# Padding moved behind the weight loads, word fetches moved ahead of a down product, and four smaller moves in an attention-and-experts kernel

## The chip, the cores and the metric

The kernel runs on one core of a Trainium2 chip. A core has five engines with instruction streams of their own: TensorE (PE; its weight loads are listed as PEld), VectorE (DVE), ScalarE (ACT), GpSimd (POOL) and SyncE (SP, which here only issues DMAs). They meet through semaphores. The metric is the device time of one execution in microseconds, lower is better.

## The reference

One transformer layer over x of 4 batches, 512 tokens and 256 features, in float32:

```python
x = x + attention(layernorm(x))       # q, k, v by 256x256 matrices, causal softmax
h = layernorm(x)
shared = swiglu(h, wg_s, wu_s, wd_s) * 0.1          # hidden width 256
affinity = sigmoid(h @ centroids.T)                  # 16 experts
_, top = top_k(affinity + gate_bias, 2)
weights = the two affinities / (their sum + 1e-9)
routed = sum over the two: weight * swiglu(h, wg[e], wu[e], wd[e])   # hidden width 128
x = x + shared + routed
```

with swiglu(x, wg, wu, wd) = (silu(x @ wg) * (x @ wu)) @ wd.

## The kernel before

Every product in float32 is made of three products of rounded parts: `split3` multiplies lo by hi, hi by lo and hi by hi (lines 279 to 281). So each weight and each operand is split in two, `..._hi` by a copy on ScalarE and `..._lo` by a subtraction on VectorE or, for the expert weights, on GpSimd.

**First stage.** Wq and Wk are transposed on TensorE (with the identity `ident`) and multiplied together into one matrix `a`. GpSimd writes the constants (`ident`, masks, index rows), then the padding tile, and computes 1/sqrt of the variances with `rsqrt`.

**Batches 0 to 3** go through one after the other (`over_batches`): queries and values, then four row blocks of scores, exponentials, transposes and products with v. During batch b the routing of batch b-1 is done: logits, choice of two experts, ranks in the experts' lists, slots. Its rows, with a result number and a weight at the end of each, are sent by GpSimd with 8 indirect DMAs to lists in DRAM, `expert_rows`, one list per expert. `rows_free` tells ScalarE and VectorE that the row buffer may be written again.

**Weights.** 18 sets (2 halves of the shared expert, 16 experts) of three 128 KB loads each go through a ring of four raw buffers (`load_weights` on SyncE). ScalarE makes the hi part at fixed places of its order of work (`weights_hi`), GpSimd the lo part (`weights_lo`), which frees the raw buffer (`w_lo_done`). So a late load holds up everything that ScalarE has queued behind it. The order of every engine is written out by hand.

**Padding.** Each list begins with one tile of 128 padding rows. SyncE writes all 16 from one tile in SBUF with a single DMA of 2 MB (line 346), after the seventh set of weights and ahead of the eighth. The tile is a part of the buffer `rows` that no load of weights touches, so row copies wait for the DMA's end (`filled`). Behind all the weights SyncE stores the transposed rows of batches 0 and 1 (`keep_x2T`, line 333); ScalarE waits for the first store (`kept`) in batch 2 before it overwrites that tile.

**Shared expert and table.** After batch 3 the shared expert runs for batches in the order 2, 0, 1, 3 (`gate`, `up`, `shared_down`).
**Routed tiles.** 47 tiles of 128 rows are loaded into a ring of eight (line 357), transposed, multiplied and scattered by GpSimd (line 508). Then the last batch's shared expert, and the final adds.

`stay_awake(to, n)` issues n matmuls of 512 columns whose result nobody reads (line 1100); the text calls them fillers.

Of the kernel before, what the change touches and what calls it, by code (L numbers as in the profile page):

```python
# [26 lines left out]
def block_causal_attention_and_moe(  # L27
# [37 lines left out]
    with ctx:  # L65
        def sb(name, shape, dt=F32):
            return ctx.enter_context(nc.sbuf_tensor(name, shape, dt))

        def sem(name):
            return ctx.enter_context(nc.semaphore(name))  # L70
# [6 lines left out]
        padding = rows[:, 0, BT - 1, :]  # L77
# [132 lines left out]
        consts = sem("consts"); table_consts_done = sem("table_consts_done")  # L210
# [94 lines left out]
        def _(sp):  # L305
# [37 lines left out]
            for n in range(3, 7):  # L343
                load_weights(n)
# [3 lines left out]
            for n in range(7, WEIGHTS):  # L348
                load_weights(n)
# [32 lines left out]
        def _(pool):  # L382
# [3 lines left out]
            def step(ins):  # L386

                done[0] += 1
                ins.then_inc(c_step, 1)
                pool.wait_ge(c_step, done[0])  # L390

            def make_padding(rows_):

                step(g.memset(rows_, 0.0))
                step(g.iota(rows_[:, D:D + 1].bitcast(U32), pattern=[[0, 1]], base=RESULTS, channel_multiplier=1))
# [3 lines left out]
                                 pattern=[[-1, P]], channel_multiplier=1))  # L399
            step(g.memset(minus_half[:], -0.5))  # L400
# [9 lines left out]
            make_padding(padding)  # L410
            step(g.iota(lane_u[:], pattern=[[0, 1]], base=0, channel_multiplier=1))
# [24 lines left out]
            def rsqrt(nth, tiles, mean_var, plus_eps, rs, mv_ready, added, ready):  # L436

                n = tiles.stop - tiles.start
                pool.wait_ge(mv_ready, nth + 1)
                g.tensor_scalar(plus_eps[:, tiles], mean_var[:, tiles, 1], LN_EPS, None, ALU.add).then_inc(added, 1)  # L440
                pool.wait_ge(added, nth + 1)
                g.tensor_tensor(rs[:, tiles], plus_eps[:, tiles], minus_half[:, 0:n], ALU.pow).then_inc(ready, 1)

# [6 lines left out]
            def name_rows(b):  # L450

                pool.wait_ge(filled, 16)
                pool.wait_ge(w_lo_done, WEIGHTS)
                pool.wait_ge(weights_done, b + 1)
                g.tensor_copy(rows_of[b][:, :, :, D].bitcast(U32), result_row[:]).then_inc(rows_named, 1)
                g.tensor_copy(rows_of[b][:, :, :, D + 1], weight[:]).then_inc(rows_named, 1)
                pool.wait_ge(rows_named, 3 * b + 2)

                g.tensor_scalar(result_row[:], result_row[:], float(2 * BT * P), None, ALU.add).then_inc(rows_named, 1)
# [16 lines left out]
            def input_rsqrt(b):  # L476
                rsqrt(b, slice(STAT_TILES[b].start, STAT_TILES[b].stop), mv1, veps1, rstd1, ln1_mv, ln1_ve, ln1_rstd)

            input_rsqrt(0)
# [9 lines left out]
            def batch(b, first, last):  # L489
                weights_lo(*LOWS[b])  # L490
                if b > 1:
                    name_rows(b - 2)
                    send_rows(b - 2)
                rsqrt(b, slice(0, BT), mv2, veps2, rstd2, ln2_mv, ln2_ve, ln2_rstd)
                if b > 1:
                    free_rows(b - 2)
# [16 lines left out]
        def _(act):  # L513
# [41 lines left out]
            def copy_rows(b, choices=range(2)):  # L555
                act.wait_ge(filled, 16)
                act.wait_ge(w_lo_done, WEIGHTS)
                if b < B - 1:
                    act.wait_ge(rows_free, b + 1)
                else:  # L560
                    act.wait_ge(pe_o, BT * B)
                act.wait_ge(ln2_done, BT * (b + 1))
                for c in choices:
                    a.activation(rows_of[b][:, c, :, 0:D], x2_of[b][:], ACT.Copy).then_inc(rows_copied, 1)
# [95 lines left out]
            for n in range(2):  # L660
                act.wait_ge(wT_done, n + 1)
                a.activation(wqkT[:, n].rearrange("p c n -> p (c n)"), bank[:, n, :], ACT.Copy).then_inc(wT_copied, 1)
# [62 lines left out]
        def _(dve):  # L725
# [44 lines left out]
            input_shift(0)  # L770
            dve.wait_ge(wv_done, 1)
# [200 lines left out]
            shared_hidden(0, 0)  # L972
            transposed(B - 1, a_x2T, d_x2T, x2T_lo, x2T_hi, 6, None, 0)
            take_ranks(B - 2, 3)
            place(B - 2)
            shared_hidden(0, 1)
# [44 lines left out]
            sums = bank[:, 4, 0:2 * EXPERT_TILES + WORDS]  # L1021
            v.tensor_copy(tile_at[:], sums[0:1, 0:EXPERT_TILES]).then_inc(tiles_done, 1)
            v.tensor_scalar(repeated[:], sums[:, EXPERT_TILES:2 * EXPERT_TILES], lane[:, 0:1], float(RESULTS),
                            ALU.is_gt, ALU.mult).then_inc(repeats_done, 1)
            v.tensor_copy(word[:], sums[0:1, 2 * EXPERT_TILES:]).then_inc(words_done, 1)
# [41 lines left out]
        def _(pe):  # L1067
# [7 lines left out]
            pe.wait_ge(consts, 1)  # L1075
# [18 lines left out]
            ins.then_inc(a_done, 1)  # L1094
            pe.wait_ge(wv_done, 2)
# [174 lines left out]
            pe.wait_ge(d_o, BT * B)  # L1270
            rank(last - 1, bank[:, 3])
# [13 lines left out]
            for half in range(HALVES):  # L1285
                gate(2, half)
                up(2, half)
            pe.wait_ge(ranks_read, 2 * B)
            shared_down(1)
# [4 lines left out]
                      start=True, stop=True).then_inc(table_sums, 1)  # L1294

# [14 lines left out]
            stay_awake(4, 6)  # L1310
# [75 lines left out]
```

## Time and profile before

| | |
|---|---|
| runs of before | 246.01, 247.91, 248.02 us; median 247.91 |
| the profiled execution | 247.98 us, of which the span is 246.2 us |
| mean granted TensorE clock | 0.938 |
| busy: PE, DVE, ACT, POOL | 81%, 63%, 59%, 53% of the span |

The span runs from the first to the last instruction; all times in rows are from its start. A row of the order in time gives start, duration, engine, line, operation, output and input, and in brackets how long the engine had stood idle before it and what ended that.

### The profile page before, as it was taken

The page shows a single profiled execution, that of the slowest core. Times are in us where ns is not written, and L with a number is a line of the kernel's source. Part 1 is how long each engine was busy: PE and PEld are TensorE (multiplying, and loading weights), DVE is VectorE, ACT ScalarE, POOL GpSimd, SP SyncE. Part 2 cuts the span into 40 slices and gives each one's busy share as a digit, 9 for nine tenths or more (in the row PEclk, how much of TensorE's full clock was granted, in tenths as well). Part 3 has the DMA queues.
Part 4 walks back from the last instruction along what each step waited for, and adds up shares of the span by engine and source line. Part 5 has one row for each costly group of instructions (what it writes and reads, how often), then busy time and mean ns, then how long its engine had stood idle before and what let it go on. Part 6 is the DMA issues. An engine that isn't in the chain of part 4 may idle for free.

```text
span 246.2 us, 4977 instructions
## 1 busy us (share of the span) xinstructions
PE 199.8 (81%) x1343; PEld 174.6 (71%) x1343; DVE 155.0 (63%) x585; ACT 145.5 (59%) x360; POOL 129.8 (53%) x156
## 2 busy tenths in 40 slices
PE   0697849987978999896989648999999999988700
PEld 0595737875767878684668546999999999976700
DVE  2187436273998599758499713766767666742875
ACT  2676835679577738565773201788888878873100
POOL 6469928226936722732377820176776767673000
PEclk9999986999999999999799977999999999999765
DMA  6986994403601700374032224466655554101996
GB/s 217 343 228 187 254 277 150 123 27 105 234 0 46 278 23 3 109 227 178 23 109 87 86 88 131 112 185 188 196 190 180 142 146 139 64 3 37 357 385 244
DMA packets 32042, 37.55 MB, mean 152 GB/s; under 512 B 3964, under 2 KB 28432, under 8 KB 31504
## 3 DMA queue, kind: packets, MB, share of 16 engines
q1 hardware_dynamic: 25760, 24.61, 34.5%
q0 software_dynamic: 3792, 8.43, 9.4%
q10 hardware_dynamic: 2464, 4.19, 5.0%
q8 instruction: 12, 0.20, 0.3%
q14 instruction: 14, 0.11, 0.1%
HBM read 22.49 MB, written 16.70 MB: 159 GB/s over the span
## 4 chain that ended last, share of the span: by engine, by line
PE 32%; DVE 17%; issue 14%; DMA 13%; POOL 12%; ACT 7%; SPq 3%; POOLq 0%; ACTq 0%; DVEq 0%
PE bank L279 9%; PE bank L280 8%; PE bank L281 8%; POOL expert_out L508 7%; DMA both<-expert_out 4%; DMA rows<-in_L_ffn_wd_dram 3%; POOL w_lo L447 3%; DMA expert_out<-y_sb,dest 3%; DMA w_raw<-in_L_ffn_wd_s_dram 3%; DVE pT L760 2%; PE bank L1100 2%; SPq L325 2%; PE bank L1316 2%; ACT w_hi L519 1%; DVE res L1063 1%
## 5 line engine op out<-in xcount | busy, mean ns | idle before, releaser
L508 POOL DMA_INDIRECT expert_out<-y_sb,dest x47 | 46.2, 984 | 35.0 <-issue 18.4
L760 DVE TENSOR_TENSOR gT_lo<-bank,gT_hi 128x256 fp32r<-128x256 f32 x47 | 19.9, 424 | 20.4 <-ACT gT_hi L697 20.2
L279 PE MATMUL bank<-w_hi,gT_lo 128*128 x94 | 30.3, 322 | 0.0
L468 POOL DMA_INDIRECT expert_rows<-rows,slot_u x24 | 24.1, 1002 | 11.7 <-issue 10.5
L281 PE MATMUL bank<-w_hi,gT_hi 128*128 x94 | 26.7, 284 | 0.0
L280 PE MATMUL bank<-w_lo,gT_hi 128*128 x94 | 26.5, 282 | 0.0
L697 ACT ACTIVATE gT_hi<-bank 128x256 fp32r<-128x256 f32 x47 | 17.5, 375 | 14.8 <-PE bank L1316 14.8
L711 ACT ACTIVATE y_sb<-bank,gate 128x256 f32<-128x256 f32 x47 | 22.3, 475 | 2.1 <-PE bank L281 0.7
L447 POOL TENSOR_TENSOR w_lo<-w_raw,w_hi 128x768 fp32r<-128x768 f32 x10 | 18.2, 1833 | 8.9 <-ACT w_hi L519 8.9
L447 POOL TENSOR_TENSOR w_lo<-rows,w_hi 128x768 fp32r<-128x768 f32 x8 | 14.6, 1837 | 11.8 <-ACT w_hi L519 11.8
L701 ACT ACTIVATE sg<-bank 128x128 f32<-128x128 f32 x47 | 13.0, 277 | 9.6 <-PE bank L281 9.6
L1316 PE MATMUL bank<-ident,ring 128*128 128x128 f32 x94 | 17.8, 273 | 0.8 <-DVE gT_lo L760 0.8
L279 PEld LDWEIGHTS bank<-w_hi,gT_lo 128*128 128x128 f32 x94 | 18.0, 191 | 0.2
L280 PEld LDWEIGHTS bank<-w_lo,gT_hi 128*128 128x128 f32 x94 | 18.0, 191 | 0.0
L760 DVE TENSOR_TENSOR pT<-bank,pT 128x512 fp32r<-128x512 f32 (+3 forms) x16 | 7.8, 488 | 15.9 <-ACT pT L613 15.9
L281 PEld LDWEIGHTS bank<-w_hi,gT_hi 128*128 128x128 f32 x94 | 17.6, 188 | 0.0
L279 PE MATMUL bank<-w_hi,hT_lo 128*128 x47 | 17.2, 365 | 0.4 <-DVE hT_lo L760 0.4
L279 PE MATMUL bank<-v_both,pT 128*128 128x256 f32 x40 | 13.2, 329 | 4.0 <-DVE pT L760 4.0
L1042 DVE TENSOR_TENSOR h<-sg,bank 128x128 f32<-128x128 f32 x47 | 13.2, 281 | 1.8 <-ACT sg L701 1.6
L760 DVE TENSOR_TENSOR hT_lo<-bank,hT_hi 128x128 fp32r<-128x128 f32 x47 | 13.4, 284 | 0.8 <-ACT hT_hi L705 0.7
L606 ACT ACTIVATE probs<-bank,nbias 128x512 f32<-128x512 f32 (+3 forms) x16 | 8.4, 524 | 9.0 <-DVE nbias L908 9.0
L1340 PE MATMUL bank<-ident,h 128*128 128x128 f32 x47 | 12.9, 275 | 0.8 <-DVE hT_lo L760 0.8
(224 smaller groups left out, 688.7 us busy)
## 6 DMA issues: line engine op xcount, KB each, us to landing
ring<-expert_rows SPq DMA_DIRECT2D x47, 129.0 KB, 2.7
both<-expert_out SPq DMA_DIRECT2D x8, 512.0 KB, 5.9
expert_rows<-rows SPq DMA_DIRECT2D x1, 2064.0 KB, 11.1
res<-in_L_attn_x_dram SPq DMA_DIRECT2D x4, 512.0 KB, 5.7
x2T_kept<-x2T SPq DMA_DIRECT2D x2, 1024.0 KB, 4.2
out_dram<-res ACTq DMA_DIRECT2D x8, 256.0 KB, 5.4
rows<-in_L_ffn_wg_dram SPq DMA_DIRECT2D x8, 128.0 KB, 2.6
rows<-in_L_ffn_wu_dram SPq DMA_DIRECT2D x8, 128.0 KB, 2.5
```

The costliest lines, as they stand in the source:

```text
L279: pe.matmul(acc, lo, rhi, start=first, stop=False)
L280: pe.matmul(acc, hi, rlo, start=False, stop=False)
L281: return pe.matmul(acc, hi, rhi, start=False, stop=last)
L447: g.tensor_tensor(w_lo[:, slot_of(n), :], raw[RAW[n]], w_hi[:, slot_of(n), :].bitcast(F32), ALU.subtract).then_inc(w_lo_done, 1)
L468: g.indirect_dma_start(expert_rows, bass.IndirectOffsetOnAxis(slot_u[:, b // (B - 1), c, t:t + 1], 0), rows_of[b][:, c, t, :], None).then_ ...
L508: g.indirect_dma_start(expert_out, bass.IndirectOffsetOnAxis(dest[:, k:k + 1], 0), y_sb[:, k, :], None, bounds_check=RESULTS - 1, oob_is_e ...
L697: a.activation(gT_hi[:, j % 4, :], bank[:, j % 2, 0:D], ACT.Copy).then_inc(a_t, 1)
L701: a.activation(sg[:, j % 2, :], bank[:, 2 + j % 2, 0:I], ACT.Silu).then_inc(a_silu, 1)
L711: a.activation(y_sb[:, k, :], bank[:, 6 + j % 2, 0:D], ACT.Copy, scale=gate[:, k:k + 1]).then_inc(a_y, 1)
L760: return v.tensor_tensor(dst, src, hi.bitcast(F32), ALU.subtract)
L1042: v.tensor_tensor(h[:, j % 2, :], sg[:, j % 2, :], bank[:, 2 + j % 2, I:2 * I], ALU.mult).then_inc(d_h, 1)
L1316: ins = pe.transpose(bank[:, j % 2, c * P:(c + 1) * P], ring[:, k, c * P:(c + 1) * P], ident[:])
```

## The change

- The padding tile gets a buffer of its own. Its DMA goes behind all weight loads, and GpSimd's naming and ScalarE's copying of rows no longer wait for it.
- TensorE's first transposes wait for `ident` alone and no longer for all constants; the wait for the others comes behind the product `a`. GpSimd computes batch 0's 1/sqrt ahead of most of its constants, and the two copies of the transposed Wq and Wk go from ScalarE to VectorE.
- In batch 2 GpSimd frees the row buffer ahead of its 1/sqrt. In batch 3 the order stays.
- After batch 3 VectorE takes the third batch's ranks and slots (`take_ranks(B - 2, 3)`, `place(B - 2)`) ahead of the transposed rows and the shared hidden product. TensorE gets eight fillers ahead of that batch's ranks.
- The table's matmul goes ahead of `shared_down(1)`, the words are the first of the three copies of its result, and the fillers ahead of the routed tiles are three and no longer six, behind waits for the other two copies.

```diff
--- before
+++ after
@@ -74,7 +74,7 @@
         cen_raw = rows[:, 1].rearrange("p t r -> p (t r)")[0:E, 0:D]
-        padding = rows[:, 0, BT - 1, :]
+        padding = sb("padding", [P, ROW])[:]
         w_hi = sb("w_hi", [P, E + HALVES, WE], F32R)
@@ -340,13 +340,11 @@
             sp.wait_ge(cenT, 1)
-            for n in range(3, 7):
+            for n in range(3, WEIGHTS):
                 load_weights(n)
                          padding.unsqueeze(1).broadcast_to([P, E, ROW])).then_inc(filled, 16)
-            for n in range(7, WEIGHTS):
-                load_weights(n)
             keep_x2T(0)
@@ -397,6 +395,7 @@
                                  pattern=[[-1, P]], channel_multiplier=1))
+            pool.sem_inc(ident_done, 1)
             step(g.memset(minus_half[:], -0.5))
@@ -408,6 +407,18 @@
             make_padding(padding)
+            def rsqrt(nth, tiles, mean_var, plus_eps, rs, mv_ready, added, ready):
+
+                n = tiles.stop - tiles.start
+                pool.wait_ge(mv_ready, nth + 1)
+                g.tensor_scalar(plus_eps[:, tiles], mean_var[:, tiles, 1], LN_EPS, None, ALU.add).then_inc(added, 1)
+                pool.wait_ge(added, nth + 1)
+                g.tensor_tensor(rs[:, tiles], plus_eps[:, tiles], minus_half[:, 0:n], ALU.pow).then_inc(ready, 1)
+
+            def input_rsqrt(b):
+                rsqrt(b, slice(STAT_TILES[b].start, STAT_TILES[b].stop), mv1, veps1, rstd1, ln1_mv, ln1_ve, ln1_rstd)
+
+            input_rsqrt(0)
             step(g.iota(lane_u[:], pattern=[[0, 1]], base=0, channel_multiplier=1))
@@ -449,7 +452,6 @@
-                pool.wait_ge(filled, 16)
                 pool.wait_ge(w_lo_done, WEIGHTS)
@@ -473,10 +475,6 @@
             pool.sem_inc(rows_free, 1)
-            def input_rsqrt(b):
-                rsqrt(b, slice(STAT_TILES[b].start, STAT_TILES[b].stop), mv1, veps1, rstd1, ln1_mv, ln1_ve, ln1_rstd)
-
-            input_rsqrt(0)
             table_consts()
@@ -491,8 +489,10 @@
                     send_rows(b - 2)
+                if b > 1 and not last:
+                    free_rows(b - 2)
                 rsqrt(b, slice(0, BT), mv2, veps2, rstd2, ln2_mv, ln2_ve, ln2_rstd)
-                if b > 1:
+                if last:
                     free_rows(b - 2)
@@ -553,7 +553,6 @@
             def copy_rows(b, choices=range(2)):
-                act.wait_ge(filled, 16)
                 act.wait_ge(w_lo_done, WEIGHTS)
@@ -657,9 +656,6 @@
             a.activation(wv_hi[:], wv_raw, ACT.Copy).then_inc(wv_done, 1)
-            for n in range(2):
-                act.wait_ge(wT_done, n + 1)
-                a.activation(wqkT[:, n].rearrange("p c n -> p (c n)"), bank[:, n, :], ACT.Copy).then_inc(wT_copied, 1)
             transposed(0, pe_xT, a_xT, xT_hi, 6, None, 0)
@@ -768,6 +764,9 @@
             input_shift(0)
+            for n in range(2):
+                dve.wait_ge(wT_done, n + 1)
+                v.tensor_copy(wqkT[:, n].rearrange("p c n -> p (c n)"), bank[:, n, :]).then_inc(wT_copied, 1)
             dve.wait_ge(wv_done, 1)
@@ -969,10 +968,10 @@
             weigh(B - 2)
-            shared_hidden(0, 0)
-            transposed(B - 1, a_x2T, d_x2T, x2T_lo, x2T_hi, 6, None, 0)
             take_ranks(B - 2, 3)
             place(B - 2)
+            transposed(B - 1, a_x2T, d_x2T, x2T_lo, x2T_hi, 6, None, 0)
+            shared_hidden(0, 0)
             shared_hidden(0, 1)
@@ -1019,10 +1018,10 @@
             sums = bank[:, 4, 0:2 * EXPERT_TILES + WORDS]
+            v.tensor_copy(word[:], sums[0:1, 2 * EXPERT_TILES:]).then_inc(words_done, 1)
             v.tensor_copy(tile_at[:], sums[0:1, 0:EXPERT_TILES]).then_inc(tiles_done, 1)
                             ALU.is_gt, ALU.mult).then_inc(repeats_done, 1)
-            v.tensor_copy(word[:], sums[0:1, 2 * EXPERT_TILES:]).then_inc(words_done, 1)
             for half in range(HALVES):
@@ -1072,7 +1071,7 @@
             pe.wait_ge(ld_wqk, 32)
-            pe.wait_ge(consts, 1)
+            pe.wait_ge(ident_done, 1)
             for n in range(2):
@@ -1092,6 +1091,7 @@
             ins.then_inc(a_done, 1)
+            pe.wait_ge(consts, 1)
             pe.wait_ge(wv_done, 2)
@@ -1268,6 +1268,7 @@
             pe.wait_ge(d_o, BT * B)
+            stay_awake(2, 8)
             rank(last - 1, bank[:, 3])
@@ -1285,13 +1286,13 @@
                 up(2, half)
-            pe.wait_ge(ranks_read, 2 * B)
-            shared_down(1)
             pe.wait_ge(table_consts_done, 1)
                       start=True, stop=True).then_inc(table_sums, 1)
+            pe.wait_ge(ranks_read, 2 * B)
+            shared_down(1)
@@ -1307,7 +1308,9 @@
             shared_down(2)
-            stay_awake(4, 6)
+            pe.wait_ge(repeats_done, 1)
+            pe.wait_ge(tiles_done, 1)
+            stay_awake(4, 3)
```

## Rows read from the trace of the kernel before

**Rows 1.** Windows: busy time of each engine, granted clock, DMA; the routed tiles.

```profile
152.00:226.00 74.00, 72.06 (x586) 70.21 (x585) 46.27 (x236) 57.44 (x190) 46.24 (x47) 1.00 0.44 129
```

**Rows 2.** Order in time, ScalarE, batch 0.

```profile
34.56 0.84 ACT L519 ACTIVATE w_hi<-rows 128x768 fp32r<-128x768 f32 x1 [3.32 <-DMA rows<-in_L_ffn_wd_dram]
...
37.01 0.84 ACT L519 ACTIVATE w_hi<-w_raw 128x768 fp32r<-128x768 f32 x1 [0.98 <-DMA w_raw<-in_L_ffn_wd_dram]
```

**Rows 3.** Order in time, TensorE, end of batch 0.

```profile
35.80 0.47 PE L1213 MATMUL bank<-ident,probs 128*128 128x128 f32 x1 [3.15 <-ACT probs L606]
...
41.96 0.58 PE L279 MATMUL bank<-xT,a_lo 128*128 128x512 f32 x1
```

**Rows 4.** Windows, end of batch 0.

```profile
37.00:38.00 1.00, 1.00 (x7) 1.00 (x7) 0.07 (x1) 0.99 (x2) 0.36 (x2) 0.50 0.22 66
```

**Rows 5.** Order in time, from the table to the routed tiles.

```profile
139.41 0.20 DVE L1022 CAST tile_at<-bank 1x48 uint32<-1x48 f32 x1 [1.71 <-PE bank L1293]
...
145.01 0.55 PE L279 MATMUL bank<-w_hi,pT 128*128 128x256 f32 x1 [5.64 <-issue]
...
145.17 0.90 SPq L357 DMA_DIRECT2D ring<-expert_rows  x2
...
150.27 1.84 PE L1100 MATMUL bank<-before_b,ones_b 128*128 128x512 bf16 x6
```

**Rows 6.** TensorE sequencer by line: ns min/median/max, first and last start us.

```profile
L1299 PEldq TENSOR_LOAD <-word x12: 294/307/487, 139.9 to 144.6; - x12
...
L1314 PEldq EVENT_SEMAPHORE  x46: 51/51/51, 148.5 to 214.8; - x46
```

**Rows 7.** DMA issues at 22.41, 24.11, 62.74: KB, us to landing.

```profile
expert_rows<-rows SPq DMA_DIRECT2D x1, 2064.0 KB, 11.1
...
rows<-in_L_ffn_wg_dram SPq DMA_DIRECT2D x1, 128.0 KB, 9.4
...
x2T_kept<-x2T SPq DMA_DIRECT2D x1, 1024.0 KB, 4.5
```

**Rows 8.** Order in time, SyncE issuing DMAs.

```profile
24.11 1.13 SPq L325 DMA_DIRECT2D rows<-in_L_ffn_wg_dram  x1
...
62.74 0.43 SPq L333 DMA_DIRECT2D x2T_kept<-x2T  x1
```

**Rows 9.** Order in time, VectorE, batches 0 and 1.

```profile
40.16 0.68 DVE L760 TENSOR_TENSOR xT<-bank,xT 128x512 fp32r<-128x512 f32 x1
...
46.35 0.15 DVE L756 SCALAR_TENSOR_TENSOR shift<-mv,rstd 128x4 f32<-128x4 f32 x1
```

**Rows 10.** Order in time, GpSimd, batch 0.

```profile
43.60 1.04 POOL L442 TENSOR_TENSOR rstd<-veps,minus_half 128x4 f32<-128x4 f32 x1
```

**Rows 11.** Order in time, ScalarE, batch 2.

```profile
77.04 0.59 ACT L526 ACTIVATE x2T<-bank 128x512 fp32r<-128x512 f32 x1
```

**Rows 12.** Order in time, first stage.

```profile
5.69 0.38 DVE L737 BATCH_NORM_AGGREGATE mv<-picked 128x2 f32<-128x6 f32 x4
...
6.44 0.11 POOL L423 MEMSET ones_e<- 128x16 f32 x1
```

**Rows 13.** Order in time, from batch 2 to batch 3.

```profile
90.66 2.01 ACT L564 ACTIVATE rows<-x 128x1024 f32<-128x1024 f32 x2 [3.58 <-POOLq L473]
...
93.18 1.29 DVE L760 TENSOR_TENSOR qT<-bank,qT 128x512 fp32r<-128x512 f32 x2 [0.18 <-ACT qT L585]
```

**Rows 14.** Order in time, after batch 3, VectorE and GpSimd.

```profile
116.13 0.17 DVE L840 TENSOR_TENSOR weight<-taff,tsum 128x8 f32<-128x8 f32 x1
...
118.55 0.21 DVE L827 TENSOR_TENSOR biased<-bank,list_at 128x64 f32<-128x64 f32 x1
...
120.48 1.11 POOL L468 DMA_INDIRECT expert_rows<-rows,slot_u  x1 [3.36 <-issue]
```

**Rows 15.** Order in time, TensorE, after batch 3.

```profile
115.31 0.20 PE L1155 MATMUL bank<-hot_b,before_b 128*128 128x80 bf16 x1 [1.99 <-DVE hot_b L822]
```

**Rows 16.** Windows, after batch 3.

```profile
118.00:120.00 2.00, 2.00 (x6) 1.11 (x6) 1.90 (x8) 1.98 (x2) 0.00 (x0) 0.50 0.00 0
```

More of the change, by code:

```diff
@@ L209, in block_causal_attention_and_moe @@
         c_step = sem("c_step")
-        consts = sem("consts"); table_consts_done = sem("table_consts_done")
+        consts = sem("consts"); ident_done = sem("ident_done"); table_consts_done = sem("table_consts_done")
         w_hi_done = sem("w_hi_done"); w_lo_done = sem("w_lo_done")
@@ L434, in table_consts @@
                 ins.then_inc(table_consts_done, 1)
[L436 to L442, printed above, removed]
             def weights_lo(*nth):
```

## Prediction

> **What bounds the kernel now.** I read the profile in this order: busy time by stage, the chain of waits, then each engine's instructions in order of time around the places that the diff touches.
>
> From 152 us to 226 us TensorE is busy for 72.06 of 74 us at the full clock [rows 1]. The change removes nothing from the 47 routed tiles there, nor from the final adds behind them, so whatever it gains must bring the start of that stretch forward. Two places ahead of it hold most of the slack. In batch 0 ScalarE stands twice for expert weights that are still on their way, 3.32 us and 0.98 us [rows 2]; TensorE waits 3.15 us for ScalarE's exponentials there [rows 3] and afterwards runs at a granted clock of 0.50, the lower of its two levels, 1.2 GHz [rows 4]. And between the shared expert and the first routed tile TensorE stands for 5.64 us [rows 5] while its sequencer fetches twelve words [rows 6].
>
> The weights were late because of what stood ahead of them. The 2 MB padding took 11.1 us from issue to landing; the gate part of the next weights, issued behind it at 24.11, took 9.4 us and so landed at 33.5 [rows 7, 8].
>
> The sum is made against the profiled execution: 246.20 us of span and 1.78 us around it, 247.98 us, within 0.1 us of the median of the three runs (247.91).
>
> **Part 1, the padding behind all weights.** These weights are still issued at 24.11, since GpSimd frees their buffer and not the padding. ScalarE is ready for them at 34.56 - 3.32 = 31.24, so any landing under 7.1 us is in time; behind the padding it was 9.4. The 3.32 us therefore go, and with them the 0.98 us, because those weights are issued right behind. The rest of ScalarE's work in batch 0 then follows without a wait, and its last transposed input, on which batch 1 starts, comes 4.30 us earlier.
>
> The clock gives back more. VectorE ends that input at 40.16 + 0.68 = 40.84 [rows 9], but TensorE starts the queries only at 41.96 [rows 3], because its last products and fillers of batch 0 run at 0.50. With the stand of 3.15 us gone I take it that the clock stays up and that TensorE is no longer later than VectorE: 41.96 - 40.84 = 1.1 us. Bounds: 0 (the clock falls all the same) and 1.1; I take the upper, since what the fall followed is removed whole. Part 1 gives 4.3 + 1.1 = 5.4 us.
>
> What is late next: GpSimd computes the next normalisation factors behind its weight conversions and ends at 43.60 + 1.04 = 44.64 [rows 10]; VectorE asks for them at 46.35 [rows 9]. VectorE moves by 5.4 us, GpSimd, which follows ScalarE's conversions, by some 4.0 to 4.3, so of 1.7 us of slack 0.3 to 0.6 is left. This is the nearest new bound; beyond it, it would cost tenths.
>
> The padding's new place is ahead of the store of transposed rows, issued at 62.74, which landed 4.5 us later [rows 7, 8]. ScalarE must not overwrite those rows before that, and comes to it at 77.04 [rows 11]. If the store waits for all of the padding, it lands at 62.74 + 11.1 + 4.5 = 78.3 and ScalarE stands for 1.3 us; if it waits for none, there are 9.8 us to spare. I take 0, because the 11.1 us were measured with weights travelling beside the padding, which here has few, and keep 1.3 as the bound. The Trainium skill, "DMA: Bandwidth & Descriptors", section Queues, rings and completion order, speaks against the move: each DMA engine consumes the descriptors of one issuing queue in ring order, so the store cannot pass the padding. The trace agrees as far as it goes (9.4 us for weights behind the padding), and by that rule the 1.3 us would be lost. Dropping the wait for the padding ahead of the row copies changes nothing: its landing at 33.5 was long past.
>
> **Part 2, the first stage.** TensorE may start on the identity alone, but what it wants next is the normalised input, so this alone gives nothing. What gives is the order on GpSimd: statistics are ready at 5.69 + 0.38 = 6.07, while GpSimd goes on with constants until 6.44 + 0.11 = 6.55 [rows 12]. With the factor first the input comes up to 0.48 us earlier. The two weight copies that move from ScalarE to VectorE fall where VectorE waits for ScalarE's conversion of Wv; without that cover they would cost two steps like the 0.68 us of [rows 9]. The constants end some 3.5 us later than before, still ahead of the values, their new first use. The shared expert's loads, which don't move, hold ScalarE in this stage too, so I take 0.4; bounds 0 and 0.5.
>
> **Part 3, rows freed earlier.** In batch 2 ScalarE waits 3.58 us for GpSimd to free the row buffer [rows 13], which stands there behind the next statistics. Moved ahead, GpSimd's wait for the landed rows stands ahead of its own factors; but by 90.66 the rows had landed, when the statistics had just come, so little is queued behind it. And the gain is small too: VectorE takes ScalarE's queries at 93.18 having waited only 0.18 us [rows 13]; its routing steps end at 93.0 and are next. So 0.2 us of the 3.58; bounds 0 and 0.2.
>
> **Part 4, the third batch's slots.** VectorE ends the chosen weights at 116.13 + 0.17 = 116.30 and takes the ranks at 118.55 [rows 14]. Moved up, slots come 2.2 us earlier, and with them GpSimd's sixteen sends, which begin at 120.48. By itself this gives nothing; it keeps the ring's loads, issued when the sends have landed, at 145.17 [rows 5], ahead of TensorE's earlier start. The shared hidden product that moves behind it is wanted by ScalarE only behind a table load.
>
> The eight fillers go where TensorE waits 1.99 us for the choice [rows 15]. At 0.31 us each, the pace of the six in [rows 5], which was partly at half clock, they take 2.5 us and would delay the ranks by 0.5; at full clock they fit. Before, the clock was at 0.50 in 118 to 120 [rows 16]. With it up, the gate product and the logits end earlier, until ScalarE's copy behind its table load is next: I take 1.1 us for the chain from there (logits, choice, lists, table); bounds -0.5 and 1.5, half of some 3 us at 0.50.
>
> **Part 5, the words.** VectorE waits 1.71 us for the table's sums, which stand behind the second down products, and then writes the words third; the loads begin at 139.9 [rows 5, 6]. Now the sums come ahead of those products and the words first, so 1.7 + 0.3 = 2.0 us earlier. The twelve loads, 0.43 us apart, then TensorE's restart at 145.01, follow once the sequencer has issued the down products. Whether it fetches while the array still multiplies decides: it passed the wait for the first tile at 148.5, while the third down products ended and the fillers began only at 150.27 [rows 5, 6], so it runs ahead by at least 1.8 us. I take 1.6 us; bounds 0.5 (it waits for the array's end) and 2.0. Three fillers fewer of 1.84/6 = 0.31 us give 0.9 us. The added waits for the table's copies ahead of the fillers were met long before. Together with the 1.1 us of part 4 that is 3.6 us; the ring's loads move by 2.2 us only, but they were issued at 145.17 and wanted behind the fillers, near 152, which leaves room for the 1.4 that they lose.
>
> Sum: 5.4 + 0.4 + 0.2 + 3.6 = 9.6 us. 247.98 - 9.6 = 238.4 us. The good ends add 0.1 + 0.4 + 0.4 = 0.9 us; one or two bad ends take 1 to 2 us.
>
> **Rivals.**
> - The words are fetched only when the array is done. For it: before, they were fetched wholly in a stand of TensorE. Against: the wait passed at 148.5. It costs 1.1 us: 239.5 us.
> - The store behind the padding holds ScalarE in batch 2: 1.3 us less, 239.7 us.
> - The routed stage starts at half clock. TensorE still stands for some 4 us during the fetches, and the clock came back only during the fillers at 150.27, over 5 us after the restart; with three fillers fewer it could come back in the tiles. A stretch of 6 us at half clock among them loses 3 us: 241.4 us.
> - The change doesn't do what it says in batch 0: the weights stay late, because GpSimd frees their buffers no earlier. Against: the 7.1 us from the issue at 24.11. It takes back some 4 us: 242.4 us.
> - Slower than before: the store again, if padding and store took so long that ScalarE's stand in batch 2 ate all 9.6 us. That needs a landing after 77.04 + 9.6 = 86.6, or 23.9 us after the issue, against 11.1 + 4.5 = 15.6 as measured. With a landing at 90 the time would be 251.4 us. Nothing in these rows moves that slowly.
>
> **How the numbers follow.** Chances: forecast 0.60; words late 0.13; store 0.10; half clock 0.09; weights still late 0.06; slower 0.02. The forecast's own range is 236.6 to 239.8. With the rivals the range is 236.5 to 242.2, its low end also for the spread of before, one of whose runs lay 1.9 us under the median. About 1% (2.5 us) is what a measurement of this kernel can tell from no change: faster by more 0.96, same 0.02 (several bad ends at once), slower 0.02.
>
> **What would show it.** Right: no wait of ScalarE for a DMA between 31 and 37; the clock at 1.00 through batch 0, and again where the gate product of the last batch runs, then near 112; queries of batch 1 near 36; word loads that begin before the second down products end; the first tile's transposes near 142. Wrong: a wait of ScalarE for the store near 71, half clock in the first tiles, or routed tiles that take longer than before.

## The result, and the profile after

The changed kernel takes 238.06 us (median of 4 runs, 236.55 to 238.81), the kernel before 247.9 us (4 runs beside them, 246.01 to 248.02): a ratio of 0.961 with a 95% interval of 0.954 to 0.968. The forecast was 238.4 us. The profiled execution took 237.41 us with a span of 235.6 us, against 247.98 and 246.2 us before.

The same instructions were looked up in both traces, in order of time. ScalarE in the first stage and batch 0, and where it meets the store and the row buffer (as [rows 2, 11, 13]):

```profile
14.10 0.84 ACT L519 ACTIVATE w_hi<-w_raw 128x768 fp32r<-128x768 f32 x1 [1.47 <-DMA w_raw<-in_L_ffn_wd_s_dram]
...
25.64 0.69 ACT L605 ACTIVATE probs<-bank,nbias 128x512 f32<-128x512 f32 x1 [1.81 <-DVE nbias L907]
...
31.76 0.83 ACT L519 ACTIVATE w_hi<-rows 128x768 fp32r<-128x768 f32 x1
...
33.10 0.84 ACT L519 ACTIVATE w_hi<-w_raw 128x768 fp32r<-128x768 f32 x1
...
72.34 0.59 ACT L526 ACTIVATE x2T<-bank 128x512 fp32r<-128x512 f32 x1
...
82.79 2.00 ACT L563 ACTIVATE rows<-x 128x1024 f32<-128x1024 f32 x2 [0.42 <-POOLq L475]
```

The two waits of 3.32 and 0.98 us for weights are gone. ScalarE meets the store without a wait, and its wait for the row buffer fell from 3.58 to 0.42 us. But the first line has a new wait for the shared expert's weights, which landed some 1 us later than before, and the first exponentials came at 25.64, 0.62 us later than before (25.02).

TensorE in order of time, from batch 1's queries to the first tile (as [rows 3, 5, 15]), and its sequencer's line (as [rows 6]):

```profile
37.39 0.50 PE L279 MATMUL bank<-xT,a_lo 128*128 128x512 f32 x1
...
110.21 0.21 PE L1155 MATMUL bank<-hot_b,before_b 128*128 128x80 bf16 x1 [0.16 <-DVE hot_b L821]
...
136.76 0.55 PE L279 MATMUL bank<-w_hi,pT 128*128 128x256 f32 x1 [3.48 <-issue]
...
142.03 0.99 PE L1100 MATMUL bank<-before_b,ones_b 128*128 128x512 bf16 x3
142.86 0.60 PE L1319 MATMUL bank<-ident,ring 128*128 128x128 f32 x4
```

```profile
L1300 PEldq TENSOR_LOAD <-word x12: 298/306/584, 131.7 to 136.3; - x12
```

The stand behind the words is 3.48 us where it was 5.64, and the fetches begin at 131.7, while the array multiplies until 133.28. Windows of the places where the clock was in question (as [rows 1, 4, 16]):

```profile
34.00:36.00 2.00, 1.90 (x14) 1.27 (x14) 1.32 (x4) 2.00 (x5) 2.00 (x2) 1.00 0.67 183
58.00:60.00 2.00, 2.00 (x10) 1.71 (x10) 1.70 (x5) 1.29 (x5) 2.00 (x2) 0.50 0.89 264
112.00:114.00 2.00, 1.75 (x9) 0.99 (x8) 1.97 (x5) 1.98 (x4) 1.08 (x2) 1.00 0.00 0
136.00:142.00 6.00, 5.24 (x24) 5.20 (x24) 0.69 (x1) 0.00 (x0) 0.00 (x0) 0.50 0.62 156
```

The clock stays at 1.00 through batch 0 and behind batch 3. It is still at 0.50 under all of the third down products, and a new stretch at 0.50 lies in batch 1. That one costs nothing: from the queries to the row copies batch 1 takes 26.41 us with it (37.39 to 63.80), and 26.43 us in words_back below, in which the stretch is missing.

Where the time came from, as the shift of the same event between the two traces:

| event | before | after | shift | step |
|---|---|---|---|---|
| batch 0's first exponentials | 25.02 | 25.64 | +0.62 | +0.62 |
| batch 1's queries | 41.96 | 37.39 | -4.57 | -5.19 |
| row copies | 68.54 | 63.80 | -4.74 | -0.17 |
| batch 3's queries taken by VectorE | 93.18 | 88.20 | -4.98 | -0.24 |
| words written | 139.71 | 131.51 | -8.20 | -3.22 |
| restart of TensorE | 145.01 | 136.76 | -8.25 | -0.05 |
| first tile | 151.95 | 142.86 | -9.09 | -0.84 |
| last scatter | 223.45 | 213.50 | -9.95 | -0.86 |
| last add | 242.96 | 232.36 | -10.60 | -0.65 |

The last two steps, 1.5 us, lie in tiles and final adds that the change doesn't touch. First to last scatter took 64.99 us before and 64.23 after, and between 64.3 and 66.0 us in the experiments that leave the tiles alone (64.89 in a second profile of the changed kernel). It varies from run to run, and this profile is on the good side.

### The profile page after: what moved, and what is told of

Read it like the earlier page. It is cut to its first block, busy times and chain, and to the rows that moved or that the text cites. A ratio compares the mean times of both kernels' runs of the same rounds, so it can differ in the third digit from the quotient of the medians.

```text
span 235.6 us, 4983 instructions
## 1 busy us (share of the span) xinstructions
PE 197.1 (84%) x1348; PEld 172.5 (73%) x1348; DVE 155.2 (66%) x587; ACT 144.6 (61%) x358; POOL 129.6 (55%) x156
## 4 chain that ended last, share of the span: by engine, by line
PE 50%; DVE 25%; ACT 8%; issue 7%; DMA 6%; POOL 2%; POOLq 0%; DVEq 0%; ACTq 0%; SPq 0%
PE bank L279 13%; PE bank L280 12%; PE bank L281 12%; PE bank L1319 4%; DMA both<-expert_out 4%; ACT xn L533 2%; DVE pT L756 2%; PE bank L1343 2%; PE bank L1069 2%; PE bank L1091 2%; ACT w_hi L519 2%; DVE res L865 1%; DMA res<-in_L_attn_x_dram 1%; DVE res L1062 1%; DVE res L1060 1%
## 5 line engine op out<-in xcount | busy, mean ns | idle before, releaser
L279 PE MATMUL bank<-v_both,pT 128*128 128x256 f32 x40 | 12.9, 322 | 3.9 <-DVE pT L756 3.6
L1041 DVE TENSOR_TENSOR h<-sg,bank 128x128 f32<-128x128 f32 x47 | 13.2, 281 | 1.7 <-ACT sg L697 1.4
L281 PE MATMUL bank<-w_hi,hT_hi 128*128 x47 | 13.4, 285 | 0.0
```

Of the source, the lines that this page charges most:

```text
L279: pe.matmul(acc, lo, rhi, start=first, stop=False)
L281: return pe.matmul(acc, hi, rhi, start=False, stop=last)
L1041: v.tensor_tensor(h[:, j % 2, :], sg[:, j % 2, :], bank[:, 2 + j % 2, I:2 * I], ALU.mult).then_inc(d_h, 1)
```

## The experiments

The kernel before took 246.6 to 246.8 us in these runs; each time is to be read by its ratio. Between two kernels about 1% is needed to tell them apart, so the single steps are read from the traces. For that, a stretch is taken from one event to another within the same trace.

**pad_alone.** The kernel before, with part 1 alone.

```diff
-        padding = rows[:, 0, BT - 1, :]
+        padding = sb("padding", [P, ROW])[:]
-            for n in range(3, 7):
+            for n in range(3, WEIGHTS):
                 load_weights(n)
             ... the padding's DMA
-            for n in range(7, WEIGHTS):
-                load_weights(n)
```

> The kernel before, with part 1 alone: padding in its own buffer, issued behind all weights, and its waits dropped. My sum gives 4.3 us of ScalarE's waits and 1.1 us of clock, so 247.9 - 5.4 = 242.5 us, with the clock at 1.00 from 34 to 38 us. If the clock falls all the same: 247.9 - 4.3 = 243.6 us. If the gain is eaten at the restart behind the table (a rival in which the words or the ring's loads set the time), over 245 us.

242.48 us, ratio 0.984 (0.979 to 0.989). First exponentials at 25.61, queries at 36.97: 11.36 us where [rows 3] and 25.02 give 16.94, so 5.58 us; counted from the start of the span the queries come 4.99 us earlier, since these exponentials were 0.59 us later. ScalarE's conversions in batch 0, VectorE's last transposed input and TensorE's queries:

```profile
31.74 0.84 ACT L516 ACTIVATE w_hi<-rows 128x768 fp32r<-128x768 f32 x1
33.08 0.84 ACT L516 ACTIVATE w_hi<-w_raw 128x768 fp32r<-128x768 f32 x1
...
36.23 0.68 DVE L756 TENSOR_TENSOR xT<-bank,xT 128x512 fp32r<-128x512 f32 x1
...
36.97 0.50 PE L279 MATMUL bank<-xT,a_lo 128*128 128x512 f32 x1
```

In the trace part 1 stands, with its clock share: the granted clock is at 1.00 through batch 0, and TensorE starts 0.06 us behind VectorE's end at 36.91, where it was 1.12 us (40.84 to 41.96). The time is less clear. The kernel before had a median of 246.62 us beside these runs, so the gain is 4.1 us, and the interval of the ratio goes from 2.7 to 5.2 us. That doesn't tell 5.4 from the 4.3 us of ScalarE's two waits alone. Part of the gap may be that the profiled execution of before, 247.98 us, lies above that median; this wasn't tested.

**pad_ahead.** The changed kernel, with the padding (its own buffer kept) issued ahead of the eighth weights.

```diff
-            for n in range(3, WEIGHTS):
+            for n in range(3, 7):
                 load_weights(n)
             ... the padding's DMA
+            for n in range(7, WEIGHTS):
+                load_weights(n)
```

> The changed kernel with one move undone: the padding, still from its own buffer, is issued ahead of the eighth weights again. Theory (it is the order of issue that counts, not the shared buffer): ScalarE's waits for weights are back in batch 0 (about 3.3 and 1.0 us), TensorE falls to half clock behind them, and the time is 238.1 + 5.2 to 5.4 = 243.3 to 243.5 us, queries of batch 1 near 42 us. Rival (the buffer counted, since rows is also a weight buffer whose reuse was tied to the padding): no wait, 238.1 us.

242.18 us, ratio 0.981 (0.975 to 0.987). The wait is back, and the same stretch takes 17.35 us (24.15 to 41.50):

```profile
34.97 0.84 ACT L521 ACTIVATE w_hi<-rows 128x768 fp32r<-128x768 f32 x1 [4.59 <-DMA rows<-in_L_ffn_wd_dram]
```

It is the order on the queue that counts, not the shared buffer. The median is 1 us below the 243.3 to 243.5 us expected, which lie at the edge of its interval (240.6 to 243.6 us).

**first_back.** The changed kernel with the first stage as before.

```diff
-            input_rsqrt(0)            # right behind make_padding
+            input_rsqrt(0)            # behind all constants
-            pe.wait_ge(ident_done, 1)
+            pe.wait_ge(consts, 1)
 ... the two copies into wqkT back on ScalarE, behind wv_hi
```

> The changed kernel with the first stage as before (factor behind all constants, the two weight copies on ScalarE, TensorE led by all constants). By my term the change's first stage gives 0.4 us: 238.1 + 0.4 = 238.5 us, and batch 0's first exponentials come at 25.0 to 26.0 us. Rival from the trace of the changed kernel, where the shared expert's weights landed 1 us later and the exponentials came 0.6 us later: the new order itself delays them, so that the old order is faster by up to 0.6 us, 237.4 us. If the later landing is chance, it differs between profiles of the same kernel and this run shows 238.1 to 238.5 us.

237.53 us, ratio 0.966 (0.960 to 0.973): no difference that can be measured. Its exponentials come at 25.47 and its queries 11.34 us later.

**after_again.** The changed kernel once more, unedited.

> The changed kernel itself once more, beside the others of this call. Theory (the later landing of the shared expert's weights in its first profile, and the length of the half-clock stretches, are chance): ScalarE's second conversion of them begins at 13.0 to 14.1 us, the first exponentials at 24.2 to 25.6, and the half-clock stretch in the stand behind the words lasts 3.3 to 6.6 us, none the same as in the first profile; about 237.3 us. Rival (the change causes the later landing): 14.1 us and 25.6 us again.

238.26 us, ratio 0.969 (0.964 to 0.973). The weights landed late again, but the exponentials did not:

```profile
14.28 0.84 ACT L519 ACTIVATE w_hi<-w_raw 128x768 fp32r<-128x768 f32 x1 [1.91 <-DMA w_raw<-in_L_ffn_wd_s_dram]
...
24.82 0.69 ACT L605 ACTIVATE probs<-bank,nbias 128x512 f32<-128x512 f32 x1 [1.79 <-DVE nbias L907]
```

```profile
136.00:138.00 2.00, 1.92 (x14) 1.95 (x15) 0.17 (x1) 0.00 (x0) 0.00 (x0) 0.90 0.20 37
138.00:140.00 2.00, 2.00 (x12) 2.00 (x10) 0.52 (x1) 0.00 (x0) 0.00 (x0) 0.50 0.89 247
140.00:142.00 2.00, 1.83 (x9) 0.89 (x8) 0.69 (x1) 0.35 (x2) 0.00 (x0) 0.75 0.83 233
```

With the new first stage the exponentials came between 24.15 and 25.64 in eleven profiles, on average at 24.84; with the old one at 25.02, 25.47 and 25.61. So the 0.62 us in the first profile were chance, and the order gives some 0.5 us there. The conversion that waits for the shared expert's weights began at 13.1 to 14.4 us with the new first stage and at 12.9 to 13.2 with the old one, so their later landing may belong to the change; the exponentials don't follow it. But from the exponentials to the queries the new first stage takes 11.73 to 11.76 us in all ten profiles that have the padding last, the old one 11.34 and 11.36 us. Some 0.4 us are lost again at one place: VectorE takes the first transposed input 0.5 us after ScalarE's end, where it was 0.1. The trace names nothing that it waits for; what holds it wasn't found. The windows show the second point: the stretch at half clock lasted 3.4 us here (0.4, 2.0 and 1.0 of the three), 6.8 us in the first profile.

**words_back.** The changed kernel with the table's sums behind the second down products and the words third.

```diff
+            shared_down(1)
             pe.matmul(bank[:, 4, ...], ones_e..., spread[:], ...)
-            shared_down(1)
...
-            v.tensor_copy(word[:], ...).then_inc(words_done, 1)
             v.tensor_copy(tile_at[:], ...); v.tensor_scalar(repeated[:], ...)
+            v.tensor_copy(word[:], ...).then_inc(words_done, 1)
```

> The changed kernel with the table's sums behind the second down products again and the words copied third; three fillers stay. Theory (the trace of the changed kernel, restart of TensorE 2.1 us further ahead than the part before it): 238.1 + 2.1 = 240.2 us. My term of 1.6 us: 239.7 us. Rival, something else (the ring's loads or the lists) sets the first tile anyway: 238.1 us.

240.13 us, ratio 0.975 (0.970 to 0.980).

```profile
132.56 0.19 DVE L1021 CAST tile_at<-bank 1x48 uint32<-1x48 f32 x1 [1.74 <-PE bank L1294]
...
138.01 0.55 PE L279 MATMUL bank<-w_hi,pT 128*128 128x256 f32 x1 [5.49 <-issue]
```

Queries to restart took 101.39 us, and 99.51 us in after_again, which has the same length of half clock: 1.9 us, and 1.6 us at the first tile (106.25 against 104.66). The order of the table and the words is worth nearly what the trace said (2.1 us).

**part4_back and slots_back.** The changed kernel with part 4 undone, and with the slots alone moved back.

```diff
-            stay_awake(2, 8)                 # part4_back alone
...
+            shared_hidden(0, 0)              # both
+            transposed(B - 1, a_x2T, ...)
             take_ranks(B - 2, 3)
             place(B - 2)
-            transposed(B - 1, a_x2T, ...)
-            shared_hidden(0, 0)
```

> The changed kernel with part 4 undone: no eight fillers, and the shared expert's first hidden product and the transposes ahead of the third batch's slots. My term: 238.1 + 1.1 = 239.2 us, with the granted clock at 0.50 for some stretch between 112 and 118 us. Rival, the clock comes back without fillers too, since TensorE stood less before it: 238.1 us. If the late slots make the ring's loads late as well (sends 2.2 us later): up to 240.3 us.

> The changed kernel with the third batch's slots behind the transposes and the first hidden product again; the eight fillers stay. Theory (slots only move GpSimd's sends; the ring's loads start when the last send has landed, 2 us behind its end, and otherwise 5.7 us behind the table): sends begin and end some 1 to 2 us later, ring's loads at 138.5 to 139.5 in place of 137.25, which the third down products and fillers still hide: 237.3 to 237.8 us. Rival (the sends' lateness reaches the first tile): a wait of TensorE for the ring's rows and up to 2 us, 239.3 us.

part4_back: 238.16 us, ratio 0.966 (0.961 to 0.971). slots_back: 237.14 us, ratio 0.966 (0.961 to 0.971). From the queries to the words' write: 94.12 us in the changed kernel, 94.62 with the slots back, 95.54 with all of part 4 back. In the seven profiles that change nothing ahead of the words and have the padding last, this stretch takes 94.10 to 94.42 us. So the fillers give 0.9 us and the slots 0.2 to 0.5 us up to there, each read from one profile. The clock in part4_back was at 0.59 from 110 to 112 and 0.56 from 112 to 114. Neither can be told from the median: at the restart part4_back had a stretch at half clock of 3.4 us, and its first tile stands at 105.87 us behind the queries, 105.47 in the first profile of the changed kernel. In slots_back SyncE starts the ring's loads later:

```profile
138.28 1.94 SPq L355 DMA_DIRECT2D ring<-expert_rows  x4
```

That is 2.25 us behind the last send's end at 136.03, and not 5.7 us behind the table's copy at 131.09, which is the distance in the changed kernel (131.59 to 137.25). TensorE's first tile at 141.38 still waits for nothing.

**fill0.** The changed kernel without the three fillers.

```diff
-            stay_awake(4, 3)
```

> The changed kernel without the three fillers ahead of the routed tiles. In the profiles so far the granted clock came back 4.9 us (one) or 6.6 us (others) after it had fallen in the stand behind the words, and the third down products took 4.2 to 5.3 us. Theory A (the fillers only bridge a wait for the ring's rows, and the clock is back near the end of the down products): first tile 0 to 0.6 us earlier, 237.5 to 238.1 us. Theory B, my rival (without fillers the tiles begin at half clock): as long as the clock stays low, a tile takes twice as long, 0.3 to 1.5 us lost, 238.4 to 239.6 us.

236.77 us, ratio 0.962 (0.957 to 0.966). The first tile comes 103.84 us behind the queries, 0.8 us earlier than in after_again (104.66), and the clock is at 0.50 from 138 to 140 and 0.86 in the half microsecond behind: it is back as the tile begins. Theory A holds; theory B falls in this profile.

**fill_stand.** The changed kernel with twelve fillers where TensorE stands.

```diff
             shared_down(1)
+            pe.wait_ge(a_gs, HALVES * 2 + 2)
+            stay_awake(5, 12)
```

> The changed kernel with twelve fillers (into a free bank, 2.5 us at full clock) between the second down products and the words, where TensorE stands 3.48 us. Theory (the sequencer runs ahead and fetches the words while the array multiplies; the stand is what makes the clock fall): the stand shrinks to about 1 us, the clock stays at 1.00 and the third down products take 2.7 us in place of 5.3: first tile up to 2.6 us earlier, 235.5 to 237.0 us. Rival (the sequencer doesn't run that far ahead, the words are fetched only when most fillers have been started): restart later by up to 2.5 us, 238.1 to 240.6 us.

236.92 us, ratio 0.961 (0.957 to 0.966). TensorE in order of time, and the window:

```profile
132.20 2.76 PE L1100 MATMUL bank<-before_b,ones_b 128*128 128x512 bf16 x12
...
136.53 0.35 PE L279 MATMUL bank<-w_hi,pT 128*128 128x256 f32 x1 [1.57 <-issue]
...
139.48 0.82 PE L1100 MATMUL bank<-before_b,ones_b 128*128 128x512 bf16 x3
```

```profile
136.00:142.00 6.00, 4.68 (x35) 4.12 (x36) 2.34 (x8) 0.66 (x3) 0.00 (x0) 1.00 0.64 171
```

The mechanism is as expected: a stand of 1.57 us, the clock at 1.00, third down products in 2.95 us in place of 5.27 or, in after_again, 4.08. The first scatter comes 110.12 us behind the queries, in the two profiles of the changed kernel 111.88 and 111.11. The fillers held the fetches up by some 0.7 us: restart 5.81 us behind the words' end, 5.10 in the changed kernel. The median doesn't show the 1.0 to 1.8 us clearly. The tiles of this profile took 65.98 us from first to last scatter, with three waits of VectorE for a scatter's landing, 2.2 us in all, the longest 1.2 us.

**wanted_rows.** One word fetched up front, the others each ahead of their tile; each ring load right behind the read of its row.

```diff
-            for n in range(WORDS):
-                take_word(n)
+            take_word(0)
...
                     if c == 0 and j + 1 < ROUTED:
+                        if (j + 1) % IDS == 0:
+                            take_word((j + 1) // IDS)
                         take_expert(j + 1)
...
-                load_tile(j, first_rows[j])
+                load_tile(j, first_row(j))
```

> The changed kernel, with the first expert word alone fetched among the down products, the other eleven each ahead of the tile that wants it, and SyncE issuing each ring load right behind the read of its row. Theory (the twelve fetches in a row are the whole 3.5 us stand, and SyncE's eight reads the whole delay of the ring's loads, 131.6 to 137.25): third down products follow the second without a stand at full clock, first tile at 137 to 139 us in place of 142.9, so 232 to 235 us if the tiles keep their pace. Rival: a fetch of 0.43 us in every fourth tile, or loads that must wait for the last sends, takes it back: 236 to 238 us or more.

240.3 us, ratio 0.977 (0.972 to 0.982), some 2 us above the changed kernel's two medians. TensorE in order of time, and SyncE's first four ring loads:

```profile
132.75 0.36 PE L279 MATMUL bank<-w_hi,pT 128*128 128x256 f32 x1
135.69 0.82 PE L1099 MATMUL bank<-before_b,ones_b 128*128 128x512 bf16 x3
139.85 0.41 PE L1317 MATMUL bank<-ident,ring 128*128 128x128 f32 x2 [3.33 <-DMA ring<-expert_rows]
141.35 0.69 PE L1317 MATMUL bank<-ident,ring 128*128 128x128 f32 x2 [1.09 <-DMA ring<-expert_rows]
142.49 0.66 PE L1317 MATMUL bank<-ident,ring 128*128 128x128 f32 x2 [0.46 <-DMA ring<-expert_rows]
```

```profile
137.62 4.15 SPq L355 DMA_DIRECT2D ring<-expert_rows  x4
```

The third down products follow the second without a stand, as expected. But the stand moved: the ring's loads started only at 137.62, 2.9 us behind the last send's end at 134.71, and TensorE waited 3.33 us for their rows. The last send had landed at 136.56, and SyncE's first read came only behind that. In the changed kernel the two bounds end together: the eight reads at 136.99, the last send's landing at 137.01. So the reads were not "the whole delay". And with a read ahead of each load the first four loads took 4.15 us, where they took 1.94 in slots_back: TensorE waited another 1.09 and 0.46 us for the next two tiles. The clock fell behind these waits (0.85, 0.50 and 0.80 from 140 to 146), and the first scatter stands at 111.69 us behind the queries: no gain. First to last scatter took 66.38 us, the longest of all; how much of that the fetches in the tiles cost wasn't measured by itself. The expectation's rival of the last sends came true.

**words_split.** Six words ahead of the third down products, six behind, no fillers.

```diff
-            for n in range(WORDS):
+            for n in range(WORDS // 2):
                 take_word(n)
             ... take_expert(0), shared_down(2), waits
-            stay_awake(4, 3)
+            for n in range(WORDS // 2, WORDS):
+                take_word(n)
```

> The changed kernel with six words fetched ahead of the third down products and six behind them, and without the three fillers. Theory (the sequencer runs some 1.5 us ahead of the array, so that six fetches, 2.6 us, leave a stand of about 1.2 us each time, and a clock that fell in a stand of 3.5 us stays at 1.00 in stands of 1.0 to 1.6 us): third down products at 134.5 in 2.8 us, first tile at 139 to 139.5 when the ring's rows have landed, 142.86 before: 233.8 to 235.0 us. Rival (two stands make the clock fall as one did, or the first tile waits longer for the ring's rows): 236 to 237.3 us.

236.64 us, ratio 0.962 (0.958 to 0.967).

```profile
133.76 0.35 PE L279 MATMUL bank<-w_hi,pT 128*128 128x256 f32 x1 [1.27 <-DVE res L865]
140.34 0.98 PE L1320 MATMUL bank<-ident,ring 128*128 128x128 f32 x3 [3.48 <-DMA ring<-expert_rows]
```

The clock stays at 1.00 through the third down products, behind a stand of 1.27 us. As in wanted_rows the stand moves to the ring's rows, whose loads started at 138.13, and the clock falls there (0.57 from 140 to 144). The first tile comes 103.70 us behind the queries, 1.0 us earlier than in after_again, but the first scatter at 111.13, where after_again has 111.11. The words are not the only bound at this place: the rows that GpSimd sends and SyncE reads back are the next one. None of fill0, fill_stand and words_split is told from the changed kernel by its time, so no better version is claimed.

**pad_twice.** The changed kernel with a second padding of the same size, into spare memory, ahead of the padding.

```diff
+            for rows_of_padding in (spare_rows, expert_rows):
-            sp.dma_start(expert_rows.rearrange(...)[0], padding...)
+                sp.dma_start(rows_of_padding.rearrange(...)[0], padding...)
```

> The changed kernel with a second padding of the same size (into spare memory) issued just ahead of the padding, so that 4 MB stand ahead of the store of transposed rows. In the changed kernel one padding took 9.5 us from its issue at 58.07 and the store, issued at 58.55, landed 11.1 us later, at 69.65, 2.7 us ahead of ScalarE's need at 72.34. Theory by the store's rival (the store lands behind all the padding ahead of it, so the spare time was near its end): landing near 69.65 + 9.5 = 79.2, ScalarE stands some 6.8 us at 72.3, and the time is 237.5 + 6.8 = 244.3 us. Rival (the store shares the DMA engines with the padding and passes it): landing near 70, no stand, 237.5 us.

246.38 us, ratio 0.997 (0.992 to 1.001): no gain is left that can be measured. DMA issues of the changed kernel at 58.07 and 58.55, with the KB and the us to landing, then those of pad_twice at 57.39, 57.86 and 60.56, ScalarE there and the window behind it:

```profile
expert_rows<-padding SPq DMA_DIRECT2D x1, 2064.0 KB, 9.5
x2T_kept<-x2T SPq DMA_DIRECT2D x1, 1024.0 KB, 11.1
```

```profile
spare_rows<-padding SPq DMA_DIRECT2D x1, 2064.0 KB, 9.7
expert_rows<-padding SPq DMA_DIRECT2D x1, 2064.0 KB, 16.7
x2T_kept<-x2T SPq DMA_DIRECT2D x1, 1024.0 KB, 16.9
```

```profile
77.47 0.60 ACT L528 ACTIVATE x2T<-bank 128x512 fp32r<-128x512 f32 x1 [5.69 <-DMA x2T_kept<-x2T]
```

```profile
76.00:83.00 7.00, 3.47 (x17) 3.50 (x18) 2.77 (x5) 4.22 (x10) 3.53 (x4) 0.51 0.62 234
```

The three landed at 67.1, 74.6 and 77.5 (expected 79.2): one behind the other, and ScalarE stood for 5.69 us. TensorE fell to half clock with it (0.51 from 76 to 83), and from the row copies to VectorE's queries it took 31.72 us where the changed kernel takes 24.40, so the stand cost 7.3 us up to there. The profiled run, 243.75 us, is near the fastest of the ten; why the others take up to 4.7 us more wasn't looked into. In the changed kernel padding and store landed at 67.6 and 69.65, 2.7 us ahead of ScalarE's need at 72.34.

## Why the prediction was right

| part | forecast | profile after | by its own runs |
|---|---|---|---|
| 1, padding behind the weights | 5.4 | 4.57 with part 2 | 5.0 to 5.6 |
| 2, first stage | 0.4 | | 0.1 |
| 3, rows freed earlier | 0.2 | 0.24 | 0.24 |
| 4, slots and eight fillers | 1.1 | 3.22 with the words | 1.1 to 1.4 |
| 5, words | 1.6 | | 1.9 |
| 5, three fillers fewer | 0.9 | 0.84 | 0.8 |

The last column is read from stretches within the traces. The forecast's sum of 9.6 us stands against 9.1 to 10.0 us by the parts' own runs, 9.09 us at the first tile of the first profile and 9.8 us between the medians. So the sum held, and its terms nearly all did. That it came out within 0.4 us is partly luck: beside after_again the kernel before had a median of 246.6 us, so that the gain there is 8.3 us, and the forecast was counted from an execution of 247.98 us.

Part 1 was right in mechanism, and in size as the traces show it; by the medians of pad_alone it is 4.1 us. It is the largest term of the sum. The bound from GpSimd's factors kept its distance: they ended at 41.18 and VectorE asked for them at 41.68. Part 3 came out as written: ScalarE's wait of 3.58 us shrank to 0.42, while VectorE gained 0.24. In pad_alone, without part 3, the stretch from the row copies to VectorE's queries is 24.64 us, and 24.40 us with it.

**The mis-sized terms.** "I take 0.4" for the first stage: the earlier input did gain some 0.5 us on average, but 0.4 us of it is lost again in batch 0 at VectorE's first transposed input, which the prediction didn't foresee. "I take 1.6 us" for the words kept 0.4 us back in case the sequencer was not yet free. It was: the first fetch came at 131.7 as the word's copy ended (131.51 + 0.15), though the array multiplied until 133.28. By words_back it is 1.9 us. Part 4's 1.1 us measured 1.1 to 1.4, of which the slots gave 0.2 to 0.5, where "by itself this gives nothing" had none. And "the ring's loads move by 2.2 us only" was low. Before, SyncE's eight reads of the table ended at 144.90 and the last send landed at 144.84, and the prediction counted the sends alone; from the queries to the first load it is 103.21 us before and 99.86 after, 3.35 us less. The sum didn't hang on it, since TensorE waited for no rows in either.

**The rivals.** "The words are fetched only when the array is done" fell by the same fetch at 131.7. The clock did come back late, at 142.4, but ahead of the first tile at 142.86, and without any filler it was back within 0.1 us of the tile's begin (fill0). "The weights stay late" fell at once.

The store is the case to learn from. Zero was the right value, for a reason that I had given only half. The Trainium skill, "DMA: Bandwidth & Descriptors", section Queues, rings and completion order, says that an engine's descriptors are consumed in ring order, and pad_twice agrees: the store landed behind 4 MB of padding when these were put ahead of it. What failed was the price that I worked out from it: 11.1 + 4.5 = 15.6 us added two durations that were each measured alone. Queued behind the padding, the store ended 2.1 us after it (69.65 - 67.57), and the padding itself took 9.5 us, so both were done 11.6 us after the first issue. The spare time was 2.7 us, so the rival missed by little, and pad_twice shows what lay behind it.

## What to carry to other kernels

On a queue that serves in order, place each transfer by who needs it next, and sum such transfers by what each adds behind the other, not by their durations alone. When a stand is removed, look for what ends just behind it: here two versions that removed the stand behind the words got a wait of 3.3 to 3.5 us for rows that were sent and must be read back. A gain that is won by filling stands should be read from stretches within a trace, and from more than one trace: in two profiles of the changed kernel the first tile came 105.47 and 104.66 us behind the queries, with half-clock stretches of 6.8 and 3.4 us, and first to last scatter took 64.23 and 64.89 us. Then hold the sum of such readings against the medians, which here gave less for part 1.

## What had not been expected of the hardware

The stretch at half clock behind the same stand lasted 6.8 us in one profile of the changed kernel and 3.4 us in another, and the third down products took 5.27 or 4.08 us by that. A stretch at half clock in batch 1 is in five of the thirteen profiles with any part of the change, and it costs next to nothing: from the queries to the row copies these took 26.40 to 26.52 us, the other eight 26.42 to 26.48. Of two paddings in a row the second added 7.5 us (67.1 to 74.6) where one alone took 9.5. And VectorE began one step 0.4 us later in every profile with the new first stage, for a reason that stays open.
